# Filling the last key step of causal attention with the first work of what comes next, in a two-sequence macaron block

## The chip, the cores and the metric

One core of a Trainium2 chip runs the whole kernel. The metric is the device time of one execution in microseconds (us). The engines are named as in the profile: PE (TensorE matmul), DVE (VectorE), ACT (ScalarE), POOL (GpSimd), SP (SyncE, which issues the DMAs here). They run side by side, each takes its own instructions in order, and semaphores order them against each other.

## What is computed

```
# x: 2 sequences of 4096 rows, D = 256
x = x + 0.5 * ffn(layernorm(x))
x = x + attention(layernorm(x))
x = x + 0.5 * ffn(layernorm(x))

attention(x): q, k, v = x Wq^T + bq, x Wk^T + bk, x Wv^T + bv
              scores = |q k^T| / 16, causal, softmax over keys    # score times its own sign
              out = (weights v) Wo^T + bo
ffn(x):       x_mixed = mix[0]*x[s-1] + mix[1]*x[s] + mix[2]*x[s+1]
              h[p] = x_mixed W1[p] + b1[p]; path[p] = h[p] W2[p] + b2[p]       # 9 paths
              p* = argmax(tanh(x_mixed Wo1 + bo1) Wo2 + bo2)
              layernorm(x + path[p*]) * gamma + beta
```

## The kernel before

The rows are cut into 16 tiles of 512 (`NTT`), 8 for each sequence (`NT`). Three stages follow one another: `ffn(0)` over the 16 tiles, `attention(b)` for sequence 0 and then 1, `ffn(1)` over the 16 tiles. The stages exchange their rows through DRAM (`x1`, `x2`). Nearly every product is split into float16 high and low parts: three matmuls stand for one, and ACT makes the high part of an operand and DVE the low part.

**Attention.** The query weights are folded onto the keys, so a tile of normalised rows, transposed, serves as keys (`KT_hi`, `KT_lo`) and as the input of a query; the rows themselves serve as values (`KV_hi`, `KV_lo`). A step `j` treats the queries of tile `j` against key tiles `m` = 0 to `j`. One block is 128 keys by 512 queries: PE `scores` (6 matmuls), ACT `absolute`, DVE `score_max`; and, once the maximum of the row is known, DVE `shifted`, ACT `probability` (an exponential and a copy), DVE `p_low`, PE `values` (6 matmuls). The blocks of step `j`'s values go beside the scores of step `j+1`; a block of the last step, `j` = 7, has no scores beside it. `group` walks over the four blocks of one key tile and calls a function `beside(i)` behind block `i`; this is where other work is put among the blocks. At the end of a step `weighted` (ACT) and `weighted_low` (DVE) take the sums out of PSUM, `output` (PE, then DVE) multiplies them with the folded output weight and adds the residual, and `output_sums` (DVE) takes the row statistics for the next layernorm.

**The seam between the sequences.** On PE, DVE, ACT and POOL, `attention` is the body of a hardware loop over `b` (`Fori`). Behind the last step it first finishes step 7's output, then starts over. The first five key tiles (`EARLY`) of the next sequence are loaded during step 7 (`load_first`, SP), but what is done with them waits: DVE takes their statistics (`first_stats`, L738), tile 0 ahead of the last output and tiles 1 to 4 behind it; POOL makes scale and shift (`first_scales`, L627); ACT and DVE normalise the rows (`key_rows`, L1274, L935); PE transposes them (`keys`, L1580); ACT and DVE copy the transposes out (`keyT_high` L1295, `keyT_low` L944); PE multiplies the first two queries (`query`, L1590) and ACT and DVE copy them out (`q_high` L1305, `q_low` L954). Then come the scores of step 0's only key tile and of step 1's first.

**The seam to the last stage.** PE, ACT and POOL wait at `attention_over` (L240) until the last output's sums are done. `ffn(1)` then runs turn by turn, each turn working on several tiles at different depths: `normalised` (ACT, L1132) and `transposed` (PE L1475, ACT L1149) five turns ahead, the mix (`middle` on ACT, `mixed_before`, `mixed_behind`, `mixed_low` on DVE, `x_high` on ACT) three ahead, `hidden` and `route` behind that, `path` and `result` last. `path(t, 0)` waits for `result(t-1)`, which is the first thing that DVE does in a turn, behind the previous turn's `result_added`.

**Space.** Three large buffers are used by all stages in turn. `R1` holds the ring of scores and also `X` and the transposed rows `nT`; `R2` holds keys and values, and in the feed-forward stage `hb`, `hm`, `mask`, `xm`; `R3` holds queries, probabilities and `U`, and there the normalised rows. PSUM banks 0 to 3 are scores, 4 and 5 the sums of the values, 6 and 7 serve everything else.

Of the kernel before, what the change touches and what calls it, by code (L numbers as in the profile page):

```python
# [49 lines left out]
def macaron(nc, x, Wq, bq, Wk, bk, Wv, bv, Wo, bo, mix, W1, b1, W2, b2, Wo1, bo1, Wo2, bo2,  # L50
# [11 lines left out]
    with ctx:  # L62
# [42 lines left out]
        N = R3[:, :]  # L105
        hb = f2.take(2 * TT)
        hm = f2.take((HC + 1) * TT)
        hhi = f2.take(2 * HC * TT, F16)
        hlo = f2.take(2 * HC * TT, F16)
        mask = f2.take(2 * HC * TT, F16)  # L110
        xm = f2.take(DC * TT)
        xhi = f2.take(XBUF * DC * TT, F16)
        xlo = f2.take(XBUF * DC * TT, F16)
        square = f2.take(SUB * D, BF16)
# [114 lines left out]
        x2_sums = sem("x2_sums")  # L229
# [9 lines left out]

        def attention_over(eng):  # L240

            wait_apart(eng, x2_sums, SUB * NTT)
# [54 lines left out]

        def over_steps(eng, step):

            for j in range(3):  # L300
                step(j)
            with eng.Fori(3, NT - 3) as j:
                step(j)
            for j in range(NT - 3, NT):
                step(j)

        def over_pairs(eng, j, pair):

            if isinstance(j, int) and j < 2:
                return  # L310
            pair(0)
            if not is_int(j, 2):
                with eng.Fori(1, j - 1) as m:
                    pair(m)
# [7 lines left out]
        def on(t):  # L322
            return 0 <= t < NTT

# [62 lines left out]
        def _(sp):  # L387
# [37 lines left out]
            def ffn(ph, src, dst):  # L425
# [3 lines left out]
                def spread(t):  # L429
# [9 lines left out]
                    sp.wait_ge(edges_set, ph + 1)  # L439
# [14 lines left out]
                for t in range(NT) if ph == 0 else range(EARLY, NT):  # L454
                    load_rows(t)
                    if t == 2 and ph == 0:
# [19 lines left out]
            def attention(b):  # L476
# [33 lines left out]
                load_residual(NT - 2, xr_beside)  # L510
                store(NT - 3)
                sp.wait_ge(xr_in, 16 * (b * NT + NT - 1))
                load_residual(NT - 1)

                first = (x1_t, (b + 1) * NT) if b + 1 < B else (x2_t, 0)
                sp.wait_ge(pv_done, blocks(sp, b, NT - 1, 0) + SUB)
                load_first(*first, range(EARLY - 1))
                store(NT - 2, xr_beside)
                sp.wait_ge(pv_done, blocks(sp, b, NT - 1, 1) + SUB)
                load_first(*first, range(EARLY - 1, EARLY))  # L520
                store(NT - 1)
# [9 lines left out]
        def _(pool):  # L531
# [71 lines left out]
            def attention(b):  # L603
# [14 lines left out]
                pool.wait_ge(x1_done, NTT)  # L618
                pool.wait_ge(pv_done, b * BLOCKS + SUB)
                for t in range(EARLY):  # L620
                    key_low(t)
                for t in range(EARLY, NT):
                    key_scale(t, FIRST_SET)
                    key_low(t)
                first_scales(b + 1, range(EARLY))
# [12 lines left out]
            with pool.Fori(0, B) as b:  # L638
                attention(b)
            attention_over(pool)  # L640
# [3 lines left out]
        def _(dve):  # L644
# [93 lines left out]
            def first_stats(n, tiles):  # L738

                for t in tiles:  # L740
                    dve.wait_ge(f_in[t], 16 * n + 16)
                    row_sums(X, t * SUB * D, FIRST_SET + t, f_stat)
                    row_moments(FIRST_SET + t, f_stat, f_var, n * EARLY + t + 1)

            def ffn(ph):
                nT_v = nT.rearrange("p (c s) -> p c s", c=DC)
                v.memset(nT_v[:, :, 0:1], 0.0)
                v.memset(nT_v[:, :, S + 1:S + 2], 0.0)
# [3 lines left out]
                dve.wait_ge(edges_set, ph + 1)  # L752
# [23 lines left out]
                def mixed_before(t, c):  # L776

                    dve.wait_ge(xa_done, DC * use(ph, t) + c + 1)
                    v.scalar_tensor_tensor(out=cols(xm, c * TT, TT), in0=cols(nT, c * NTC + t % NT * TT, TT),
                                           scalar=kmix[:, c, 0:1], in1=cols(xm, c * TT, TT), op0=ALU.mult, op1=ALU.add)\  # L780
                        .then_inc(mix_part, 1)

                def mixed_behind(t, c):
                    if t % NT < NT - 1:
                        dve.wait_ge(nT_done, use(ph, t) + 2)
                    dve.wait_ge(mix_part, DC * use(ph, t) + c + 1)
                    v.scalar_tensor_tensor(out=cols(xm, c * TT, TT), in0=cols(nT, c * NTC + t % NT * TT + 2, TT),
                                           scalar=kmix[:, c, 2:3], in1=cols(xm, c * TT, TT), op0=ALU.mult, op1=ALU.add)\
                        .then_inc(mix_done, 1)

                def mixed_low(t):
                    at = use(ph, t) % XBUF * DC * TT
                    dve.wait_ge(xhi_done, use(ph, t) + 1)
                    v.tensor_tensor(cols(xlo, at, DC * TT), xm, cols(xhi, at, DC * TT), ALU.subtract)\  # L794
                        .then_inc(xlo_done, 1)

# [16 lines left out]
                def result_added(t):  # L813
# [3 lines left out]
                    v.tensor_tensor(n_rows(t), n_rows(t), x_rows(t), ALU.add).then_inc(x1_done, 1)  # L817

# [44 lines left out]
                def turn(t):  # L863
                    here, choice, mix, last = on(t + HIDDEN), on(t + ROUTE), on(t + MIX), on(t - 1)
# [7 lines left out]
                    if mix:  # L872
                        mixed_before(t + MIX, 0)
                    if choice:
                        route(t + ROUTE, 1)
                    if mix:
                        mixed_before(t + MIX, 1)
                    if choice:
                        route(t + ROUTE, 2)
                    if mix:  # L880
                        mixed_behind(t + MIX, 0)
                    if choice:
                        route(t + ROUTE, 3)
                    if mix:
                        mixed_behind(t + MIX, 1)
# [14 lines left out]
                    if mix:  # L900
                        mixed_low(t + MIX)
# [5 lines left out]
                    elif first_of(ph, t):  # L907
                        first_stats(0, first_of(ph, t))
# [16 lines left out]
            def attention(b):  # L925
                def key_stats(t, i):
# [8 lines left out]
                def key_rows(t):  # L935
# [841 lines left out]
```

## Time and profile before

| | us |
|---|---|
| median of 3 runs | 1474.88 (1474.14 to 1475.48) |
| the profiled execution | 1474.2 |
| its span, first to last instruction | 1472.4 |
| PE busy | 1342.4 (91%) |
| DVE busy | 1186.2 (81%) |
| ACT busy | 925.2 (63%) |
| POOL busy | 312.9 (21%) |
| granted TensorE clock, mean over the span | 0.975 |

Busy time is the union of an engine's instructions. The span begins 1.8 us short of the execution's whole time; the median of the runs is 0.7 us above the profiled execution. The stages follow each other: `ffn(0)` to about 303 us, sequence 0 to about 740 us, sequence 1 to about 1180 us, then `ffn(1)`.

### The profile page before, as it was taken

To read this page: it belongs to the slowest core of one execution; us is meant where nothing else is said; L and a number is where in the kernel's file an instruction comes from. 1 tells how busy PE (TensorE), PEld (TensorE's weight loads), DVE (VectorE), ACT (ScalarE), POOL (GpSimd) and SP (SyncE) were. 2 spreads that over 40 slices of the span, in tenths; PEclk is the share of its full clock that TensorE was granted. 3 is DMA by queue.
4 is the path that set the end of the run, shared out by engine and by line. 5 is a ranking of instruction groups with operands and counts; after the bars stand their busy time and mean duration, and the time that the engine had idled before them with its cause. 6 is when DMAs were issued, how large, how long until landed. Compare 5 with 4: busy or idle time off the path is not lost.

```text
span 1472.4 us, 26024 instructions
## 1 busy us (share of the span) xinstructions
PE 1342.4 (91%) x7700; PEld 777.0 (53%) x7700; DVE 1186.2 (81%) x2346; ACT 925.2 (63%) x1717; POOL 312.9 (21%) x359
## 2 busy tenths in 40 slices
PE   3999999959999999998968999999998959999995
PEld 2577766734455454544334455454544336777764
DVE  5999998866787787778866788777778857989986
ACT  5676766266666767666755666766666766776641
POOL 2255553531001000000040101000000023555422
PEclk9999999979999999999979999999999969999998
DMA  5143433210010000103010010000103021333321
GB/s 156 51 124 108 119 97 102 82 65 1 29 44 16 28 29 0 44 0 115 1 45 1 29 44 16 28 29 1 44 0 115 1 74 50 108 104 108 91 78 58
DMA packets 86994, 82.27 MB, mean 56 GB/s; under 512 B 8539, under 2 KB 86884, under 8 KB 86884
## 3 DMA queue, kind: packets, MB, share of 16 engines
q1 hardware_dynamic: 86884, 80.91, 18.3%
q8 instruction: 56, 0.92, 0.3%
q14 instruction: 54, 0.44, 0.1%
HBM read 55.43 MB, written 25.46 MB: 55 GB/s over the span
## 4 chain that ended last, share of the span: by engine, by line
PE 72%; DVE 11%; issue 9%; ACT 5%; POOL 2%; DVEq 0%; DMA 0%; ACTq 0%; POOLq 0%; SPq 0%
PE PS L1434 64%; PE PS L1442 2%; PE PS L1530 2%; PE PS L1503 1%; DVE R L987 1%; ACT R L1285 1%; DVE x_st L1007 1%; DVE R L981 1%; DVE st L725 1%; POOL R L583 1%; ACT R L1322 1%; ACT R L1326 1%; PE PS L1512 1%; DVE R L809 1%; POOL y_rstd L573 1%
## 5 line engine op out<-in xcount | busy, mean ns | idle before, releaser
L1434 PE MATMUL PS<-R 128*128 128x512 f16 (+3 forms) x3456 | 715.3, 362 | 30.9 <-DVE R L987 21.0
L1434 PEld LDWEIGHTS PS<-R 128*128 128x128 f16 (+1 forms) x3456 | 326.1, 98 | 390.8 <-DVE R L987 35.1
L987 DVE TENSOR_TENSOR R<-R 128x512 f16<-128x512 f32 (+3 forms) x288 | 188.5, 655 | 91.4 <-ACT R L1326 89.8
L1313 ACT ACTIVATE R<-PS 128x512 f32 (+5 forms) x288 | 160.0, 558 | 160.4 <-PE PS L1434 159.4
L1322 ACT ACTIVATE R<-R 128x512 f32 (+4 forms) x288 | 169.6, 589 | 51.3 <-DVE R L981 49.8
L1434 PE MATMUL PS<-R,w_hi 128*128 128x512 f16 x640 | 197.0, 390 | 4.3 <-DVE R L794 4.3
L1434 PE MATMUL PS<-w_hi,R 128*128 128x256 f16 x1024 | 187.7, 273 | 4.5 <-DVE R L800 4.5
L1326 ACT ACTIVATE R<-R 128x512 f16<-128x512 f32 (+3 forms) x288 | 171.1, 594 | 26.4
L981 DVE TENSOR_TENSOR R<-R,max_row 128x512 f32 (+4 forms) x288 | 187.0, 649 | 0.3
L550 POOL TENSOR_SCALAR veps<-mv 128x4 f32<-128x4 f32 x48 | 13.4, 279 | 793.3 <-DVE mv L732 649.5
L975 DVE TENSOR_TENSOR run_max<-run_max,R 128x512 f32<-128x512 f32 (+3 forms) x272 | 173.9, 639 | 9.1 <-DVE run_max L975 1.7
L1434 PE MATMUL PS<-w_lo,R 128*128 128x256 f16 x512 | 139.6, 273 | 0.0
L1434 PE MATMUL PS<-R,w_lo 128*128 128x512 f16 x320 | 124.6, 389 | 0.0
L854 DVE SCALAR_TENSOR_TENSOR R<-PS,b1c,R 128x512 f32<-128x512 f32 x128 | 93.5, 742 | 37.4 <-PE PS L1434 36.7
L1434 PEld LDWEIGHTS PS<-w_hi,R 128*128 128x128 f16 x1024 | 100.2, 98 | 31.0 <-DVE R L800 7.3
L1442 PE MATMUL PS<-ident,R 128*128 128x128 f32 x384 | 60.3, 306 | 51.4 <-ACT R L1145 30.2
L1434 PEld LDWEIGHTS PS<-R,w_hi 128*128 128x128 f16 x640 | 61.2, 104 | 53.4 <-issue 6.7
L1203 ACT ACTIVATE R<-R 128x256 bf16<-128x256 f32 x128 | 51.6, 404 | 55.9 <-DVE R L800 55.9
L1442 PEld LDWEIGHTS PS<-ident,R 128*128 128x128 f32 x384 | 50.9, 159 | 58.8 <-issue 23.5
L860 DVE TENSOR_TENSOR R<-R 128x1024 f16<-128x1024 f32 x64 | 77.8, 1215 | 0.0
L1151 ACT ACTIVATE R<-PS 128x1024 f32<-128x1024 f32 x32 | 32.8, 1025 | 69.9 <-PE PS L1442 69.7
L615 POOL TENSOR_TENSOR R<-R 128x1024 f16<-128x1024 f32 x16 | 33.9, 2132 | 200.1 <-ACT R L1292 200.1
(121 smaller groups left out, 1782.4 us busy)
## 6 DMA issues: line engine op xcount, KB each, us to landing
R<-x_scratch SPq DMA_DIRECT2D x48, 512.0 KB, 4.5
x_scratch<-R SPq DMA_DIRECT2D x32, 512.0 KB, 3.1
R<-oh_scratch SPq DMA_DIRECT2D x32, 320.0 KB
R<-in_L_attn_x SPq DMA_DIRECT2D x16, 512.0 KB, 4.9
R<-oh_scratch SPq DMA_DIRECT2D x32, 256.0 KB
out<-R SPq DMA_DIRECT2D x16, 512.0 KB, 3.1
R<-in_L_ffn_W SPq DMA_DIRECT2D x2, 288.0 KB
R<-in_L_ffn_W SPq DMA_DIRECT2D x1, 512.0 KB
```

Of the source, the lines that this page charges most:

```text
L615: g.tensor_tensor(cols(KV_lo, t * SUB * D, SUB * D), rows_in[t], cols(KV_hi, t * SUB * D, SUB * D), ALU.subtract).then_inc(a_lo, 1)
L854: v.scalar_tensor_tensor(out=at, in0=ps_h[:, h_bank[g, c], :], scalar=b1c[:, c:c + 1], in1=chunk(mask, t, c), op0=ALU.add, op1=ALU.mult).t ...
L860: v.tensor_tensor(chunk(hlo, t, c, n), masked_chunk(t, c, n), chunk(hhi, t, c, n), ALU.subtract)\
L975: v.tensor_tensor(run_max[:, lo:], run_max[:, lo:], cols(ring, at, TT - lo), ALU.max)\
L981: v.tensor_tensor(cols(ring, at, TT - lo), cols(ring, at, TT - lo), max_row[:, lo:], ALU.subtract)\
L987: v.tensor_tensor(p_lo[:, i * TT + lo:(i + 1) * TT], pf[:, (i % 2) * TT + lo:(i % 2 + 1) * TT], p_hi[:, i * TT + lo:(i + 1) * TT], ALU.sub ...
L1203: ins = a.activation(cols(square, u * D, D), cols(n_rows(t), u * D, D), ACT.Square, accum_out=y_sq[:, u:u + 1])
L1313: a.activation(cols(ring, ring_m + i * TT + lo, TT - lo), ps_s[:, i, lo:], ACT.Abs, scale=1.0 / (QS * XS * D ** 0.5)).then_inc(abs_done, 1)
L1322: a.activation(p, cols(ring, ring_n + i * TT + lo, TT - lo), ACT.Exp)\
L1326: a.activation(p_hi[:, i * TT + lo:(i + 1) * TT], p, ACT.Copy).then_inc(phi_done, 1)
L1434: ins = t_.matmul(dst, w, xx, start=start and n == 0, stop=stop and n == last, skip_group_check=skip)
L1442: ins = t_.transpose(dst[:, u * P:(u + 1) * P], cols(rows, u * D + c * P, P), ident[:, :])
```

## The change

- The last step's key tiles are written out one by one (no inner loop), and `following(m, i)` is called behind block `i` of key tile `m`. In sequence 0 it is `next_keys`: rows, transposes and copies of the next sequence's key tiles 0 to 2 and its first two queries. In sequence 1 it is `next_tiles`: `normalised` and `transposed` of the last stage's tiles 0 and 1.
- The loop over `b` is a Python loop: the code of the two sequences stands one behind the other. Sequence 1 begins with the scores of its first key tile, and the last output of sequence 0, key tiles 3 and 4 and that group's maxima go among each other.
- The statistics of the next sequence's first tiles are no longer taken at the seam: `added_sums` takes them in `ffn(0)`, in turns 9 to 13, and `first_moments` makes mean and variance in step 6. The first tiles of the last stage use the sums that attention had already stored.
- `attention_over` is gone; the last output uses PSUM banks 4 and 5, and the `R2` areas are laid out in another order, so that the last stage's first parts overlay what is free.
- On SP `load_first` moves ahead of two stores and a residual load, and the last stage's tiles 5 to 7 are loaded at the end of sequence 1.

```diff
 # DVE
-            def first_stats(n, tiles):        # statistics of the first tiles at each seam
+            def first_stats(tiles):           # ... now of sequence 0 alone, within ffn(0)
...
+            def first_moments(n, t):
+                if n < B:
+                    tile = n * NT + t
+                    dve.wait_ge(x1_sums, (n - 1) * EARLY + t + 1)
+                else:
+                    tile = t
+                    dve.wait_ge(x2_sums, SUB * (t + 1))
+                for u in range(SUB):
+                    ins = v.bn_aggr(mv[:, FIRST_SET + t, u, :], sums_at(tile, u))
+                ins.then_inc(f_var, 1)
...
+                def added_sums(t):
+                    dve.wait_ge(x1_done, t + 1)
+                    for u in range(SUB):
+                        ins = v.bn_stats(sums_at(t, u), cols(n_rows(t), u * D, D))
+                    ins.then_inc(x1_sums, 1)
...
                     if last:
                         result_added(t - 1)
+                        if ph == 0 and 0 <= t - 1 - NT < EARLY:
+                            added_sums(t - 1)
...
+                def next_keys(m, i):
+                    if m == 3 and i < SUB:
+                        key_row(2, i, b + 1)
+                    if m == 4 and 2 <= i < SUB:
+                        ahead_key_low(0, i - 2)
+                    if m == 5 and 2 <= i < SUB:
+                        ahead_key_low(1, i - 2)
+                    if m == 6 and i < DC:
+                        q_low(0, i, b + 1)
+                    if m == 6 and 2 <= i < SUB:
+                        ahead_key_low(2, i - 2)
+                    if m == NT - 1 and 3 <= i <= SUB:
+                        q_low(1, i - 3, b + 1)
+                def next_tiles(m, i):
+                    if m == 5 and i == 0:
+                        set_beginnings()
+                        dve.wait_ge(edges_set, 3)
...
+                        if is_int(j, NT - 2):         # first_pair of step 6
+                            first_moments(b + 1, i)
...
+                else:                                 # b == 1, in place of the opening of b == 0
+                    maxima = superblock(0, 0, True)
+                    weighted_low(-1)
+                    for i in range(2):
+                        score_max(*maxima[i])
+                    output(s_last, 0)
+                    output(s_last, 1)
+                    for c in range(DC):
+                        keyT_low(AHEAD_KEYS, c, LATE_BANK)
+                    score_max(*maxima[2])
+                    output(s_last, 2)
+                    score_max(*maxima[3])
+                    output(s_last, 3)
+                    key_rows(AHEAD_KEYS + 1)
+                    for c in range(DC):
+                        keyT_low(AHEAD_KEYS + 1, c, LATE_BANK)
+                    for u in range(SUB):
+                        output_sums(s_last, u, xr)
                 over_steps(dve, step)
-                first_stats(b + 1, range(1))
-                weighted_low(NT - 1)              # and the outputs, their sums, and
-                first_stats(b + 1, range(1, EARLY))
...
-            with dve.Fori(0, B) as b:             # the same on ACT, PE and POOL
+            for b in range(B):
                 attention(b)
 # ACT
+                def next_keys(m, i):
+                    if 2 <= m < 4:
+                        key_row(m - 2, i, b + 1)
+                    if m == 4 and i < DC:
+                        keyT_high(0, i, ahead_key_bank(0), b + 1)
+                    if m == 5 and i < DC:
+                        keyT_high(1, i, ahead_key_bank(1), b + 1)
+                    if m == 5 and i >= 2:
+                        q_high(0, i - 2, b + 1)
+                    if m == 6 and i < DC:
+                        keyT_high(2, i, ahead_key_bank(2), b + 1)
+                    if m == NT - 1 and 1 <= i <= DC:
+                        q_high(1, i - 1, b + 1)
+                def next_tiles(m, i):
+                    if m == 3 and i == 0:
+                        normalised(1, 0)
+                    if m == 4 and i == 0:
+                        normalised(1, 1)
+                    if m == 5 and i == 0:
+                        transposed(1, 0)
+                    if m == 6 and i == 0:
+                        transposed(1, 1)
...
+                else:
+                    weighted(-1)
+                    group(None, (0, 0, True), None, lambda i: None)
+                    absolute(SUB - 1, True, blocks(act, b, 0, 0), ring_at(act, 0, 0))
+                    for u in range(SUB):
+                        key_row(AHEAD_KEYS, u)
+                    key_high(0)
+                    keysT_late(AHEAD_KEYS)
+                    key_high(1)
+                    keysT_late(AHEAD_KEYS + 1)
+                    for t in range(2, EARLY):
+                        key_high(t)
 # PE
+                def next_keys(m, i):
+                    if m == 3 and i < DC:
+                        pe.wait_ge(abs_done, (b + 1) * BLOCKS + SUB)
+                        keys(0, i, ahead_key_bank(0) , b + 1)
+                    if m == 4 and i < DC:
+                        keys(1, i, ahead_key_bank(1), b + 1)
+                    if m == 5 and i < DC:
+                        if i == 0:
+                            keys_wait(0, b + 1)
+                            pe.wait_ge(x2_done, SUB * (b * NT + NT - 1))
+                        query(0, (b + 1) * SPARE, i)
+                    if m == 5 and i >= 2:
+                        keys(2, i - 2, ahead_key_bank(2), b + 1)
+                    if m == 6 and i >= 2:
+                        if i == 2:
+                            keys_wait(1, b + 1)
+                        query(1, (b + 1) * SPARE + 1, i - 2)
+                def next_tiles(m, i):
+                    if m == 4 and i == 0:
+                        pe.wait_ge(x2_done, SUB * (b * NT + NT - 1))
+                        transposed(1, 0)
+                    if m == 5 and i == 2:
+                        transposed(1, 1)
...
+                else:
+                    keys_wait(AHEAD_KEYS - 1)
+                    group((0, 0, True), None, lambda i: None)
+                    for u in range(2):
+                        output(b * NT - 1, b * SPARE + 2, u)
+                    for c in range(DC):
+                        keys(AHEAD_KEYS, c, LATE_BANK)
+                    for u in range(2, SUB):
+                        output(b * NT - 1, b * SPARE + 2, u)
+                    keys_wait(AHEAD_KEYS)
+                    for c in range(DC):
+                        keys(AHEAD_KEYS + 1, c, LATE_BANK)
                 group((1, 0, False), None, lambda i: None)
                 over_steps(pe, step)
-            attention_over(pe)                    # and on ACT and POOL
```

## Rows read from the trace of the kernel before

**Rows 1.** Timeline of PE at the first seam: start, us, operation, idle before
```profile
699.96 31.79 PE L1434 MATMUL PS<-R 128*128 128x512 f16 x144
734.21 0.28 PE L1434 MATMUL PS<-wvo_hi,R 128*128 128x257 f16 x1 [2.46 <-DVE R L993]
...
737.12 0.27 PE L1434 MATMUL PS<-wvo_hi,R 128*128 128x257 f16 x1
740.53 1.09 PE L1442 MATMUL PS<-ident,R 128*128 128x128 f32 x8 [3.14 <-issue]
...
762.56 5.12 PE L1434 MATMUL PS<-R 128*128 128x512 f16 x24 [1.95 <-DVE R L947]
...
768.40 5.34 PE L1434 MATMUL PS<-R 128*128 128x512 f16 x24
773.58 0.60 PE L1660 MATMUL PS<-ident,run_max 128*128 128x128 f32 x4
```

**Rows 2.** Windows of the first seam: us, busy by engine, granted clock, DMA
```profile
731.75:773.60 41.85, 26.80 (x138) 15.29 (x138) 26.16 (x80) 22.63 (x39) 17.70 (x34) 0.80 0.12 40
...
763.00:768.00 5.00, 5.00 (x28) 2.83 (x27) 1.35 (x4) 1.70 (x4) 1.49 (x1) 0.66 0.00 0
```

**Rows 3.** Chain of waits within sequence 0's last step
```profile
702.82 2.76 PE PS L1434 x12
...
705.72 2.76 PE PS L1434 x12
...
720.12 5.43 PE PS L1434 x24
```

**Rows 4.** Timeline of PE, ACT and DVE at the second seam
```profile
1149.66 22.51 PE L1434 MATMUL PS<-R 128*128 128x512 f16 x105
...
1195.07 1.03 PE L1434 MATMUL PS<-R,w_hi 128*128 128x512 f16 x2 [0.65 <-DVE R L794]
...
1179.85 2.07 ACT L1145 ACTIVATE R<-R,shift,rstd 128x256 f32<-128x256 f32 x4 [6.54 <-DVE x_st L1007]
...
1189.92 1.41 DVE L779 SCALAR_TENSOR_TENSOR R<-R,kmix 128x512 f32<-128x512 f32 x2 [1.26 <-ACT R L1159]
```

**Rows 5.** Timeline of ACT: the last step and the first seam
```profile
723.42 0.63 ACT L1322 ACTIVATE R<-R 128x512 f32<-128x512 f32 x1 [0.18 <-DVE R L981]
724.13 0.63 ACT L1326 ACTIVATE R<-R 128x512 f16<-128x512 f32 x1
...
734.95 2.07 ACT L1285 ACTIVATE R<-R,key_shift,key_rstd 128x256 f32<-128x256 f32 x4 [2.05 <-POOL key_shift L634]
741.22 1.08 ACT L1298 ACTIVATE R<-PS 128x512 f16<-128x512 f32 x2 [4.19 <-PE PS L1442]
...
769.13 2.95 ACT L1292 ACTIVATE R<-R 128x1024 f16<-128x1024 f32 x3
```

**Rows 6.** Timeline of DVE at the first seam
```profile
730.45 1.40 DVE L725 BATCH_NORM_STATS2 st<-R 128x6 f32<-128x256 f32 x4
732.00 0.38 DVE L732 BATCH_NORM_AGGREGATE mv<-st 128x2 f32<-128x6 f32 x4
...
749.48 1.29 DVE L947 TENSOR_TENSOR R<-PS,R 128x512 f16<-128x512 f32 x2 [2.88 <-ACT R L1298]
750.68 1.37 DVE L940 TENSOR_SCALAR R<-R,key_rstd,key_shift 128x256 f32<-128x256 f32 x4
```

**Rows 7.** Window of two turns' length in the first feed-forward stage
```profile
165.00:180.00 15.00, 15.00 (x105) 10.74 (x104) 14.88 (x30) 10.51 (x21) 8.26 (x7) 1.00 0.34 99
```

**Rows 8.** Timeline in the first stage, turns 9 to 13: DVE's result, PE's paths
```profile
210.84 1.22 DVE L800 SCALAR_TENSOR_TENSOR R<-PS,R 128x1024 f32<-128x1024 f32 x1
...
212.11 0.28 PE L1434 MATMUL PS<-w_hi,R 128*128 128x256 f16 x1
245.64 0.28 PE L1434 MATMUL PS<-w_hi,R 128*128 128x256 f16 x1 [1.81 <-DVE R L800]
262.03 0.28 PE L1434 MATMUL PS<-w_hi,R 128*128 128x256 f16 x1 [1.10 <-DVE R L800]
```

More of the change, by code:

```diff
@@ L311, in over_pairs @@
             pair(0)
-            if not is_int(j, 2):
+            if is_int(j, NT - 1):
+                for m in range(1, j - 1):
+                    pair(m)
+            elif not is_int(j, 2):
                 with eng.Fori(1, j - 1) as m:
@@ L323, in on, with rows_on, mix_on @@
             return 0 <= t < NTT
+        def rows_on(ph, t):
+            return on(t) and not (ph == 1 and t < AHEAD_ROWS)
+        def mix_on(ph, t):
+            return on(t)
         def x_rows(t):
@@ L510, in attention @@
                 load_residual(NT - 2, xr_beside)
+                first = (x1_t, (b + 1) * NT) if b + 1 < B else (x2_t, 0)
+                sp.wait_ge(pv_done, blocks(sp, b, NT - 1, 0) + SUB)
+                load_first(*first, range(EARLY - 1))
                 store(NT - 3)
@@ L513, in attention @@
                 load_residual(NT - 1)
[L515 to L518, printed above, removed]
                 sp.wait_ge(pv_done, blocks(sp, b, NT - 1, 1) + SUB)
                 load_first(*first, range(EARLY - 1, EARLY))
+                store(NT - 2, xr_beside)
+                if b == B - 1:
+                    sp.wait_ge(pv_done, blocks(sp, b, NT - 1, 2) + SUB)
+                    for t in range(EARLY, NT):
+                        sp.dma_start(rows4(x_rows(t)), dram_tile(x2_t, t)).then_inc(x_in[t % NT], 16)
                 store(NT - 1)
@@ L749, in ffn, with set_beginnings @@
+            nT_edges = nT.rearrange("p (c s) -> p c s", c=DC)
+            def set_beginnings():
+                v.memset(nT_edges[:, :, 0:1], 0.0)
                 v.memset(hb[0:DM, :], XS * WS)
@@ L863, in turn @@
                 def turn(t):
-                    here, choice, mix, last = on(t + HIDDEN), on(t + ROUTE), on(t + MIX), on(t - 1)
+                    here, choice, mix, last = on(t + HIDDEN), on(t + ROUTE), mix_on(ph, t + MIX), on(t - 1)
                     rows = on(t + STATS) and not early(ph, t + STATS)
@@ new lines, in _, with normalised @@
+            nT_v = nT.rearrange("p (c s) -> p c s", c=DC)
+            def normalised(ph, t):
+                g, i = use(ph, t), rows_set(ph, t)
+                if early(ph, t):
+                    act.wait_ge(f_shift, B * EARLY + t + 1)
+                    act.wait_ge(f_in[t], 16 * (B + 1))
+                else:
+                    act.wait_ge(n_shift, counted(ph, t) + 1)
+                if ph == 1 and not early(ph, t):
+                    act.wait_ge(x_in[t % NT], 16 * loads(ph, t))
+                if t >= NT:
+                    act.wait_ge(stored, 16 * (g - NT + 1))
+                elif ph == 1 and t == EARLY:
+                    act.wait_ge(x2_stored, 16 * NTT + 1)
+                for u in range(SUB):
+                    ins = a.activation(cols(n_rows(t), u * D, D), cols(x_rows(t), u * D, D), ACT.Identity,
+                                       bias=shift[:, i, u:u + 1], scale=rstd[:, i, u:u + 1])
+                ins.then_inc(n_done, 1)
@@ L1242, in turn @@
                 def turn(t):
-                    here, choice, mix, last = on(t + HIDDEN), on(t + ROUTE), on(t + MIX), on(t - 1)
+                    here, choice, mix, last = on(t + HIDDEN), on(t + ROUTE), mix_on(ph, t + MIX), on(t - 1)
                     if ph == 0 and t == -MIX:
@@ new lines, in transposed, with hidden @@
+            def transposed(ph, t):
+                g = use(ph, t)
+                pe.wait_ge(n_done, g + 1)
+                if g >= 1:
+                    pe.wait_ge(nT_done, g)
+                for c in range(DC):
+                    ins = transpose_rows(ps_n[:, c, :], n_rows(t), c)
+                ins.then_inc(nT_psum, 1)
+            def hidden(ph, t, c):
+                g = use(ph, t)
+                if c == 0:
+                    pe.wait_ge(xlo_done, g + 1)
+                before = h_before[g, c]
+                if before and before[1] == 0:
+                    pe.wait_ge(hb_done, before[0] + 1)
+                elif before:
+                    pe.wait_ge(hm_done, HC * before[0] + before[1] + 1)
+                x_at = g % XBUF * DC * TT
+                split_product(ps_h[:, h_bank[g, c], :],
+                              [((w1_hi[:, d, c * P:(c + 1) * P], w1_lo[:, d, c * P:(c + 1) * P]),
+                                (cols(xhi, x_at + d * TT, TT), cols(xlo, x_at + d * TT, TT)))
+                               for d in range(DC)], True, True).then_inc(h_psum if c else h0_psum, 1)
```

395 lines of the change are left out of this document (206 added, 189 removed).

## The prediction

> **What bounds the kernel now.** I read the page's slices first, then the windows around the two seams, then the timelines of PE, ACT and DVE there, and last the first feed-forward stage, since the change puts work there too.
>
> At the first seam PE ends the last values of sequence 0 at 699.96 + 31.79 = 731.75 and starts step 0 of sequence 1, the transposes of the maxima, at 773.58 [rows 1]: 41.8 us, of which PE is busy 26.8 at a granted clock of 0.80 on average [rows 2]. So no engine is the bound there; a chain is: sums out of PSUM, outputs, statistics on DVE, scales on POOL, rows on ACT, transposes, copies, queries, scores. At the second seam the last values end at 1149.66 + 22.51 = 1172.17 and the first `hidden` product starts at 1195.07: 22.9 us [rows 4].
>
> Within the last step three engines are close together. A block's six matmuls take 5.34 / 4 = 1.3 us on PE [rows 1]; ACT's exponential and copy take 0.63 each, 1.26, and ACT waits 0.18 ahead of one exponential [rows 5]. The chain moves by 2.90 us for two blocks in the inner loop (702.82 to 705.72), 1.45 each, and by 5.43 for four written out, 1.36 each [rows 3]. So what is put between the blocks finds only 0.1 to 0.2 us of room in each.
>
> In the first feed-forward stage PE is busy 15.00 of 15 us and DVE 14.88 [rows 7]: DVE has no room either.
>
> **The change, part by part.** T is the end of the last values, before and after.
>
> *Opening of sequence 1: from 41.8 to 20 us behind T.* Scores of the first key tile: four blocks of falling width, 2.5 / 4 of 5.34 = 3.3 us [rows 1], so ACT has the last absolute value at T+3.8. The sums are ready for the outputs at T+2.5, as before [rows 1], and outputs 0 and 1 fit beside. ACT normalises tile 3 in 2.07 (T+5.9), PE transposes it in 1.0 (T+6.9), ACT copies the value rows of tile 0 and the two transposes, 1.08, to T+8.0; DVE's low parts, 0.64 each, end at T+8.7 [rows 1, 5, 6]. Then DVE has in its queue two narrow maxima (under 0.64 each) and two outputs (3.2 us for four on PE and DVE together, so about 0.7 each), to T+11.3, and only then tile 4's rows, 1.37: T+12.7. PE, which waits for them with the second group of scores behind, transposes to T+13.7 and does that group in 5.34: T+19.0. ACT meanwhile makes two copies of tile 4 (1.08) and three of value rows (2.95), to T+17.5, and its first three absolute values to T+19. I add 1 us because the clock fell to 0.66 from 763 to 768 behind a pause of 1.95 us [rows 1, 2], and here PE pauses for about 4 us ahead of tile 4. T+20, so 21.8 saved. SP's loads move ahead and are not late: in the old order tiles 0 to 4 were there long before DVE took them. Bounds: T+17 (DVE's chain shorter by its two outputs, no clock dip) to T+26 (tile 4's transposes and the second group at half clock, 6.3 us more).
>
> *Step 7 of sequence 0: 8.5 us longer.* ACT gets 8 row operations (2 x 2.07) and 10 copies (0.54 each): 9.5 us. PE gets 24 transposes (3 x 1.04) and 24 matmuls (5.2): 8.3. DVE gets 4 row operations (1.37) and 10 low parts (0.64): 7.8 [rows 1, 5, 6]; `q_low` is taken as long as `keyT_low`, the nearest row. Key tiles 2 and 3 are ACT's: 4 x 1.26 + 2.07 = 7.1 against 5.8 now, so 1.3 each; tile 4 adds 0.4. In tiles 5 and 6 PE has 4 x 1.28 + 2.6 + 1.0 = 8.7 and 4 x 1.28 + 2.6 = 7.7. ACT waits for the queries behind it. So these tiles take 16.4 in place of 8 x 1.4 = 11.2, and the diagonal's 3.2 stay. Sum 5.2 + 3.0 = 8.2, and 0.3 for DVE's operations ahead of `shifted`. Bounds: 5.9 (ACT's 9.5 less 24 x 0.15 of room) to 25.6 (all three added up, nothing beside anything).
>
> *Opening of the last stage: 9.9 us earlier.* Before, `normalised`, transposes and copy of tiles 0 and 1 lay between the last sums (1179.85) and the mix (1189.92); from the mix to `hidden` it is 5.15 [rows 4]. After, the mix follows DVE's sums at T+7.7, with a small memset 0.2: T+7.9 + 5.15 = T+13.0 against T+22.9. Tile 2's rows and transposes lie beside DVE's outputs. What follows `hidden` hangs on it as before.
>
> *Step 7 of sequence 1: 3.8 us longer.* ACT gets twice 2.07 and twice a copy of 1024 columns (2.95 / 3 = 1.0): 6.2 [rows 5], in four lumps. Behind a lump DVE has run ahead, and ACT then goes at its own 1.26 instead of 1.45: over the 16 blocks of tiles 3 to 6 that is 16 x 1.26 + 6.2 = 26.4 against 23.2, 3.2 more. I add 0.6 because it will not reach 1.26 everywhere. PE's two sets of transposes (1.04 each) lie in its waits for ACT. Bounds: 2.5 to 8.3 (all added).
>
> *Statistics in `ffn(0)`: 5.6 us lost.* `added_sums` puts four BN_STATS, 1.40 [rows 6], between `result_added` and the next `result`, five times. PE waits for that `result`: in turn 12 for 1.81 us, in turn 13 for 1.10, and in turn 10 its path starts at 212.11, as the `result` ends at 212.06 [rows 8]. Turn 14 stands the same way. Only between turns 10 and 11, where DVE takes no input sums any more, is there room. So 4 x 1.40. Bounds: 4.2 to 7.0. This speaks against the change: the seam pays, a full stage is charged.
>
> *Small parts.* `first_moments` puts 5 x 0.38 [rows 6] on DVE in step 6 of both sequences, where DVE also takes sums; PE has two products in a block there, so most is covered; uncovered it costs 3.8, I take 1.0. Taking the statistics off the seam (five times 1.40 and 0.38) and the loop's return (3.14 us of "issue" on PE [rows 1]) are within the 41.8 and not counted again. The other waits that SP, POOL and PE get or lose are on things that are ready earlier.
>
> **The sum.** (21.8 - 8.5) + (9.9 - 3.8) - 5.6 - 1.0 = 12.8 us saved. The profiled execution has 1474.2: 1461.4; its median stands 0.7 higher: 1462.
>
> **Rivals.**
> - *The moved work does not overlap at all (slower).* Place: step 7. Each added instruction lies on the loop DVE, ACT, DVE, PE. Price: 25.6 and 8.3 in place of 8.5 and 3.8: 12.8 - 17.1 - 4.5 = -8.8, so 1484. For it: blocks have only 0.1 to 0.2 us of room. Against: ACT's, PE's and DVE's pieces mostly stand in different blocks or run at once. It decides from 25 us of lengthening in both steps together; I have 12.3.
> - *The clock stays at its lower level through the opening.* Tile 4's transposes and the second group at 1.2 GHz cost 6.3 more, 5.3 beyond my 1.0: 1467. For it: the dip at 763 to 768 [rows 2]. Against: PE here has 3.3 us of scores and the outputs right behind dense work, and ACT's copies hold step 0 back to T+19 anyway. The Trainium skill (TensorE: Matmul & The Clock Gate, "Why this matters for your kernels") says that a pause between bursts of matmuls brings the half clock back; the trace agrees with its 0.66. By that rule alone this rival would be the forecast.
> - *More is saved.* ACT alone sets step 7 (5.9 and 2.5), the statistics cost 4.2 and the opening needs T+19: 1.0 + 2.6 + 1.3 + 1.4 = 6.3 more, so 1456; with T+17 1454.
> - *Part of the overlap fails.* Lengthening of 20 to 25 us in both steps: 1470 to 1475, no change worth the name.
>
> **Chances.** About 0.2%, 3 us, is what a measurement of this kernel tells from no change. Forecast (1457 to 1465): 0.52. More saved (1450 to 1457): 0.20. Clock (1465 to 1470): 0.14. Part of the overlap fails: 0.07. Slower rival: 0.07. Faster: the first three and a little of the fourth, 0.87; same 0.06; slower 0.07. The range 1453 to 1471 leaves out the slower rival, half of the fourth and a part of the second.
>
> **What would show it.** Step 0's transposes of the maxima about 20 us behind the last values, with a pause of PE of about 4 us ahead of the last transposes; step 7 of sequence 0 longer by 8 to 9 us, PE dense in key tiles 5 and 6 and ACT in 2 and 3; `hidden` of tile 0 about 13 us behind the last values of sequence 1; turns 9 to 13 of `ffn(0)` longer by 5 to 6 us in all, PE waiting there for `result`. I am wrong if step 7 grows by the sum of all engines, if `ffn(0)` hides its sums, or if the opening is held by something that I have as ready, such as POOL's low parts of the values or the stores on SP.

## The result and the profile after

Six runs of each kernel: before 1475.7 us (1474.14 to 1476.59), after 1469.3 (1467.11 to 1469.94), ratio 0.9955 with a 95% interval of 0.9942 to 0.9967. So 6.4 us were saved where 12.8 were forecast. Measured again later (a0 below), the same two kernels gave 0.9953 (0.9937 to 0.9970).

The profiled execution took 1467.11, the fastest of the six; its span is 1465.3, 7.1 below the 1472.4 of before. PE is busy 1339.6, DVE 1178.7, ACT 923.4, POOL 326.1; nothing in these totals tells of the change. The following lengths, from one landmark in the timelines to the next, do. "Step 0" and "step 7" stand for their transposes of the maxima on PE, "`weighted`" for ACT's first instruction behind a sequence's last values (0.1 behind T).

| stretch | before | after | saved | forecast |
|---|---|---|---|---|
| start to step 0 of sequence 0 (`ffn(0)`) | 333.1 | 341.2 | -8.1 | -5.6 |
| to its step 7 | 345.5 | 346.0 | -0.5 | -0.5 |
| step 7 to `weighted` | 53.3 | 61.9 | -8.7 | -8.5 |
| `weighted` to step 0 of sequence 1 | 41.7 | 22.7 | 19.0 | 21.8 |
| to its step 7 | 345.4 | 345.9 | -0.5 | -0.5 |
| step 7 to `weighted` | 53.3 | 58.4 | -5.1 | -3.8 |
| `weighted` to `hidden` of the last stage | 22.8 | 12.4 | 10.4 | 9.9 |
| to the end of the span | 277.3 | 276.7 | 0.6 | 0 |

The saved lengths add up to 7.1. Two of the eight rows miss the forecast by more than 2 us: `ffn(0)` and the opening of sequence 1.

First `ffn(0)`. The timeline of PE after (start, us, operation, in brackets the idle time before and what ended it) answers to [rows 8]:

```profile
213.55 0.28 PE L1606 MATMUL PS<-w_hi,R 128*128 128x256 f16 x1 [1.44 <-DVE R L843]
...
248.83 0.28 PE L1606 MATMUL PS<-w_hi,R 128*128 128x256 f16 x1 [3.57 <-DVE R L843]
...
268.33 0.28 PE L1606 MATMUL PS<-w_hi,R 128*128 128x256 f16 x1 [2.54 <-DVE R L843]
...
285.90 0.28 PE L1606 MATMUL PS<-w_hi,R 128*128 128x256 f16 x1 [1.37 <-DVE R L843]
```

L843 is `result`. PE's waits for it grew in four turns, 10, 12, 13 and 14: by 1.44, by 3.57 - 1.81 = 1.76, by 2.54 - 1.10 = 1.44 and by 1.37, together 6.0. Behind the longest of them something is added. The windows of that turn, `result` to `result`, before (first) and after; the columns are PE, PEld, DVE, ACT and POOL busy, granted clock, DMA share and GB/s:

```profile
244.37:260.75 16.38, 15.11 (x102) 10.54 (x102) 15.44 (x32) 9.42 (x21) 8.44 (x9) 1.00 0.36 103
```

```profile
247.56:267.07 19.51, 16.96 (x102) 11.07 (x102) 16.93 (x36) 9.42 (x21) 8.61 (x9) 0.91 0.28 81
...
248.80:255.00 6.20, 6.17 (x35) 3.71 (x36) 5.18 (x12) 1.75 (x9) 4.32 (x3) 0.72 0.25 81
```

The turn is 3.1 us longer, DVE's work in it only 1.5. PE has the same 102 matmuls and is busy 1.85 longer: the granted clock, 1.00 over the whole turn in the kernel before, is 0.72 in the 6.2 us behind the wait of 3.57 (the last of these windows). The chain of waits has the same 30 matmuls in it, before (first) and after:

```profile
245.64 4.09 PE PS L1434 x30
```

```profile
248.83 5.77 PE PS L1606 x30
```

So the pause costs its own length and 1.7 us more. Turn 9's `result` stands at 194.5 us in both kernels; from there on it falls back step by step (turn 10: 210.84, after 212.28), and the last one of the stage is 7.7 us late (302.07, after 309.74): the waits' 6.0 and these 1.7.

Now the first seam. The timeline of PE, ACT, DVE and POOL after answers to [rows 1, 5, 6]:

```profile
745.70 6.68 PE L1606 MATMUL PS<-R 128*128 128x512 f16 x48
...
754.71 1.09 PE L1614 MATMUL PS<-ident,R 128*128 128x128 f32 x8 [1.01 <-ACT R L1393]
763.37 1.94 PE L1614 MATMUL PS<-ident,R 128*128 128x128 f32 x8 [6.25 <-DVE R L995]
765.10 6.92 PE L1606 MATMUL PS<-R 128*128 128x512 f16 x24
771.86 0.60 PE L1866 MATMUL PS<-ident,run_max 128*128 128x128 f32 x4
...
749.16 1.02 ACT L1461 ACTIVATE R<-PS 128x1024 f16<-128x1024 f32 x1 [2.06 <-PE PS L1606]
...
757.99 2.23 DVE L1035 TENSOR_TENSOR run_max<-run_max,R 128x256 f32<-128x256 f32 x1
...
761.85 1.37 DVE L995 TENSOR_SCALAR R<-R,key_rstd,key_shift 128x256 f32<-128x256 f32 x4
...
755.69 4.25 POOL L640 TENSOR_TENSOR R<-R 128x1024 f16<-128x1024 f32 x2 [115.82 <-ACT R L1416]
```

The chain is the one that was forecast: PE pauses ahead of the transposes of tile 4, which wait for DVE's rows (L995). Two things in it are slower. One of DVE's maxima took 2.23 us, beside POOL's low parts of the values (L640, `key_low`); a wider one of 128 x 384, shortly before, took 0.56. And behind the pause of 6.25 the clock is low:

```profile
764.00:768.00 4.00, 4.00 (x14) 2.11 (x13) 2.70 (x6) 3.25 (x5) 1.03 (x1) 0.50 0.00 0
```

0.50 is the lower of the two levels, 1.2 GHz. The eight transposes take 1.94 in place of 1.09, and step 0 follows 22.7 us behind `weighted`.

Third, the last steps and the second seam, PE and ACT after, which answer to [rows 3, 4]:

```profile
711.60 1.47 PE L1606 MATMUL PS<-R 128*128 128x512 f16 x6 [0.27 <-DVE R L1047]
...
1147.44 5.54 PE L1606 MATMUL PS<-R 128*128 128x512 f16 x24 [1.74 <-DVE R L1047]
...
1160.39 4.33 PE L1606 MATMUL PS<-R 128*128 128x512 f16 x18 [1.48 <-DVE R L1047]
...
1188.57 1.03 PE L1606 MATMUL PS<-R,w_hi 128*128 128x512 f16 x2 [5.97 <-DVE R L801]
...
1176.20 1.02 ACT L1461 ACTIVATE R<-PS 128x1024 f16<-128x1024 f32 x1 [1.52 <-PE PS L1606]
```

In step 7 of sequence 0 PE waits a quarter of a microsecond ahead of most blocks in key tiles 2 to 4, as at 711.60 (not where transposes of the next keys stand ahead of the block), and is dense in 5 and 6. In step 7 of sequence 1 it waits 1.7 and 1.5 us behind ACT's lumps (`normalised`, `transposed`). `hidden` follows 12.4 behind `weighted`.

### The profile page after: what moved, and what is told of

Read it like the earlier page. It is cut to its first block, busy times and chain, and to the rows that moved or that the text cites. A ratio compares the mean times of both kernels' runs of the same rounds, so it can differ in the third digit from the quotient of the medians.

```text
span 1465.3 us, 24657 instructions
## 1 busy us (share of the span) xinstructions
PE 1339.6 (91%) x7700; PEld 776.1 (53%) x7700; DVE 1178.7 (80%) x2326; ACT 923.4 (63%) x1717; POOL 326.1 (22%) x359
## 3 DMA queue, kind: packets, MB, share of 16 engines
q1 hardware_dynamic: 86884, 80.91, 18.3%
## 4 chain that ended last, share of the span: by engine, by line
PE 65%; DVE 14%; issue 9%; ACT 7%; POOL 2%; DMA 1%; DVEq 0%; ACTq 0%; POOLq 0%; SPq 0%
PE PS L1606 59%; DVE R L1047 2%; PE PS L1614 2%; DVE R L1041 2%; PE PS L1704 2%; ACT R L1450 2%; PE PS L1675 2%; ACT R L1454 2%; DVE x_st L1069 1%; DVE run_max L1035 1%; ACT R L1409 1%; POOL R L608 1%; DVE R L852 1%; DVE st L751 1%; DMA R<-in_L_attn_x 1%
## 5 line engine op out<-in xcount | busy, mean ns | idle before, releaser
L1450 ACT ACTIVATE R<-R 128x512 f32<-128x512 f32 (+4 forms) x288 | 169.7, 589 | 50.7 <-DVE R L1041 49.9
L1041 DVE TENSOR_TENSOR R<-R,max_row 128x512 f32<-128x512 f32 (+4 forms) x288 | 186.8, 648 | 0.5 <-ACT max_row L1514 0.5
L575 POOL TENSOR_SCALAR veps<-mv 128x4 f32<-128x4 f32 x48 | 16.4, 343 | 658.8 <-issue 376.6
L1606 PEld LDWEIGHTS PS<-w_hi,R 128*128 128x128 f16 x1024 | 100.3, 98 | 37.3 <-DVE R L843 13.4
L640 POOL TENSOR_TENSOR R<-R 128x1024 f16<-128x1024 f32 x16 | 34.2, 2153 | 308.5 <-ACT R L1416 308.5
L1317 ACT ACTIVATE R<-R 128x256 bf16<-128x256 f32 x128 | 51.6, 404 | 61.9 <-DVE R L843 61.9
L608 POOL TENSOR_TENSOR R<-R,beta_b 128x1024 f32<-128x1024 f32 x32 | 75.3, 2353 | 4.9 <-DVE R L901 4.7
```

Source lines behind the costliest of these rows:

```text
L608: g.tensor_tensor(rows4(x_rows(t)), rows4(x_rows(t)), beta_b[:, :].unsqueeze(1).to_broadcast([P, SUB, D]), ALU.add).then_inc(xb_done, 1)
L1041: v.tensor_tensor(cols(ring, at, TT - lo), cols(ring, at, TT - lo), max_row[:, lo:], ALU.subtract)\
L1317: ins = a.activation(cols(square, u * D, D), cols(n_rows(t), u * D, D), ACT.Square, accum_out=y_sq[:, u:u + 1])
L1450: a.activation(p, cols(ring, ring_n + i * TT + lo, TT - lo), ACT.Exp)\
L1606: ins = t_.matmul(dst, w, xx, start=start and n == 0, stop=stop and n == last, skip_group_check=skip)
```

## The experiments

The theory: the mechanism is the forecast one, and half of the gain is lost in two places, in `ffn(0)` because `added_sums` stands where DVE has no room (and the pause that it makes on PE lowers the clock), and in the opening because of POOL and the clock. The rivals: the statistics cost the same wherever they stand, as DVE is full; and the opening is bound by the chain of data whatever POOL and the clock do. A further question is whether the second seam's fill, whose row in the table is near its forecast, is what brings the gain there.

**The unchanged kernel again (a0).** It was run on the same chip as e4, e6 and e7, without an edit.

> The changed kernel itself once more, beside the kernels of this call: 1467 to 1470, ratio to the kernel before 0.9945 to 0.9965 by every theory.

1470.08 us against 1476.14, ratio 0.9953 (0.9937 to 0.9970). From turn 9's `result` to the stage's last one it took 117.0 us here, 115.25 in the first profile and 107.54 before. Here turn 13 has a stretch of lower clock as well as turn 12:

```profile
249.56:268.89 19.33, 16.78 (x102) 11.25 (x102) 16.93 (x36) 9.42 (x21) 8.61 (x9) 0.91 0.29 82
268.89:288.15 19.26, 17.88 (x100) 12.11 (x100) 13.59 (x32) 4.89 (x12) 7.75 (x9) 0.91 0.31 86
```

In the first profile turn 13 took 17.57 us at 1.00, behind the same wait of 2.54. Four of the kernels below (e2, e3, e5, e6) leave the first stage as it is, and took 116.2 to 116.5. So the statistics cost 7.7 to 9.5 us in six executions.

**The sums in another place of the turn, one turn later (e1).**

```
                             input_sum(t + STATS, u)
+                    if ph == 0 and 0 <= t - 2 - NT < EARLY:
+                        added_sums(t - 2)
...
                         result_added(t - 1)
-                        if ph == 0 and 0 <= t - 1 - NT < EARLY:
-                            added_sums(t - 1)
```

> The five sets of statistics of the first stage move from behind result_added to the place one turn later, between the second and the third masked product, where the stage before had its input sums and where DVE waits 0.8 to 2.2 us for PE. Theory (the sums delay the next turn's result on DVE, PE waits for that result, and the longest of these waits also takes the clock down): the first stage loses 7.7 us in the changed kernel and at most 2 here, so about 1463. Rival (the first stage is longer for another reason, the new layout of the buffers or the new code): still about 7 us lost, 1469.

1461.41 us, ratio 0.9911 (0.9895 to 0.9928): below the whole interval of after. The window of turn 12 in this kernel:

```profile
245.14:261.96 16.82, 15.29 (x102) 10.54 (x102) 16.66 (x37) 9.48 (x21) 8.46 (x9) 1.00 0.34 100
```

DVE does 16.66 of work in a turn of 16.82, with the sums in it and the clock at 1.00; before it was 15.44 in 16.38. Turn 9's `result` to the last takes 108.2 us, 0.7 more than before. The three kernels below that have the sums in this place too give 0.7 (e7) and twice 2.1 (e8, e9). PE's wait for `result` in turn 12 is 2.15 us in all four; e1 and e7 keep their clock at 1.00 behind it, while in e8 and e9 the turn has 0.91 and takes 18.1. DVE had room, then, but not behind `result_added`: what stands there holds the next `result`, for which PE waits; in the other place the sums fill what DVE had left idle. The rival that they cost the same anywhere falls, at 2.1 too.

**PE kept busy in the pause of turn 12 (e4).** Unused matmuls are added; nothing is left out.

```
+                    if ph == 0 and t == FOLD + 1:
...
+                        for n in range(14):
+                            t_.matmul(ps_n[:, n % DC, :], w1_hi[:, 0, 0:P], cols(xhi, x_at, TT),
+                                      start=True, stop=True)
```

> PE does 14 additional matmuls of 512 columns in turn 12 of the first stage, ahead of the path that waits for the result, in the pause of 3.57 us; the statistics stay where the change put them. Theory (the pause takes the clock down and costs 1.7 us by itself): the 30 matmuls behind the pause take 4.1 us instead of 5.8, the first stage is 1.7 us shorter, 1467.6. Rival (the 5.8 us are something else, such as waits for masks): no change, 1469.

1466.88 us, 0.9939 (0.9922 to 0.9956), which overlaps with after: not told apart. The windows of turns 12 and 13, PE's waits for `result` in them, and the chain's 30 matmuls of turn 12:

```profile
247.96:265.80 17.84, 16.01 (x106) 10.65 (x104) 16.85 (x37) 9.42 (x21) 8.62 (x9) 1.00 0.31 89
265.80:285.05 19.25, 17.88 (x100) 12.10 (x100) 13.58 (x31) 4.89 (x12) 7.75 (x9) 0.91 0.31 87
```

```profile
249.24 0.28 PE L1606 MATMUL PS<-w_hi,R 128*128 128x256 f16 x1 [0.55 <-DVE R L843]
...
267.06 0.28 PE L1606 MATMUL PS<-w_hi,R 128*128 128x256 f16 x1 [2.54 <-DVE R L843]
```

```profile
249.24 4.09 PE PS L1606 x30
```

Turn 12 has its clock back and is 1.7 us shorter than in the first profile (17.84 against 19.51), and the 30 matmuls take 4.09 again. That shows that the clock was the surplus. In turn 13 the wait of 2.54 is followed by the lower clock (0.91, 19.25), as in a0 and e2 (19.26 and 19.25), which have no added matmuls; that the added ones brought it there is not shown. From turn 9's `result` to the last it takes 115.1 us, where the unchanged stage takes 115.25 to 117.0: what the remedy is worth is lost in that spread. Keeping the wait short, as e1 does, is worth more.

**POOL held back in the opening (e2).**

```
                 if b == 0:
                     pool.wait_ge(x1_done, NTT)
+                else:
+                    pool.wait_ge(a_rows[AHEAD_KEYS + 1], b + 1)
                 for t in range(EARLY):
                     key_low(t)
```

> POOL's low parts of sequence 1's value rows wait until DVE has made tile 4's rows. Theory (POOL's and DVE's two-operand work on the same memory slow each other: the maximum of 256 columns took 2.23 us beside a POOL subtraction, 0.42 without): that maximum goes back to 0.42, step 0's transposes come 21 us behind the last values instead of 22.8, about 1467.5. Rival (the maximum is slow because of what it waits for): still 2.2 us, 22.8 and 1469.

1466.42 us, 0.9950 (0.9933 to 0.9966): the total can't tell it from after. The timeline of DVE, POOL and PE can, as step 0 stands 22.2 to 22.9 us behind `weighted` in the five executions that leave the opening as it is:

```profile
759.29 0.42 DVE L1037 TENSOR_TENSOR run_max<-run_max,R 128x256 f32<-128x256 f32 x1
...
762.81 10.48 POOL L640 TENSOR_TENSOR R<-R 128x1024 f16<-128x1024 f32 x5 [121.32 <-DVE R L997]
...
762.87 1.40 PE L1616 MATMUL PS<-ident,R 128*128 128x128 f32 x8 [4.10 <-DVE R L997]
764.07 6.73 PE L1608 MATMUL PS<-R 128*128 128x512 f16 x24
770.63 0.60 PE L1868 MATMUL PS<-ident,run_max 128*128 128x128 f32 x4
```

The maximum takes 0.42 in place of 2.23, and step 0 follows 19.8 behind `weighted` (750.81) in place of 22.7. The pause is down to 4.10, about the forecast "about 4"; the group behind it still takes 6.73, at the lower clock.

**PE kept busy in the opening's pause (e3).** Again unused matmuls, 24 of them.

```
                     keys_wait(AHEAD_KEYS)
+                    for n in range(24):
+                        t_.matmul(PS[:, LATE_BANK + n % DC, :], cols(KT_hi, 0, P), cols(q_hi, 0, TT),
+                                  start=True, stop=True)
```

> PE does 24 additional matmuls of 512 columns, into a bank that is free then, during its pause of 6.3 us ahead of tile 4's transposes. Theory (the pause takes the clock to its lower level): the transposes take 1.0 instead of 1.94 and the second group of scores 5.3 instead of 6.9, so step 0 comes at 20.4 us behind the last values instead of 22.8: 1467. Rival (ACT's copies hold the opening, not PE): the matmuls are fast but step 0 comes at 22 or later, 1469.

1467.66 us, 0.9955 (0.9939 to 0.9972): again no difference in the total. PE's timeline:

```profile
759.11 5.35 PE L1969 MATMUL PS<-R 128*128 128x512 f16 x24 [0.34 <-DVE R L1007]
764.94 1.09 PE L1614 MATMUL PS<-ident,R 128*128 128x128 f32 x8 [0.48 <-DVE R L995]
765.87 5.34 PE L1606 MATMUL PS<-R 128*128 128x512 f16 x24
771.05 0.60 PE L1866 MATMUL PS<-ident,run_max 128*128 128x128 f32 x4
```

The transposes start 14.1 behind `weighted` (750.80), as after (14.2), but they take 1.09 and the group 5.34, and the granted clock from there to step 0 is 1.00. Step 0 is 20.25 behind `weighted`: the clock's price is 2.4.

**The group of scores ahead of the wait for key tile 4 (e5).** The edit on PE is shown; on ACT the group's absolute values move ahead of tile 4's copies in the same way.

```
+                    group((1, 0, False), None, lambda i: None)
                     keys_wait(AHEAD_KEYS)
                     for c in range(DC):
                         keys(AHEAD_KEYS + 1, c, LATE_BANK)
-                group((1, 0, False), None, lambda i: None)
+                if b == 0:
+                    group((1, 0, False), None, lambda i: None)
```

> PE does the second group of scores (step 1's first key tile) ahead of tile 4's transposes, and ACT takes three of its absolute values ahead of tile 4's copies: real work in PE's pause. Theory (the opening is a chain over DVE to tile 4's rows, and all that stands behind tile 4 on PE and ACT waits without need): step 0's first transposes at 16 us behind the last values instead of 22.8, of which ACT's three value copies take back about 3: 1465. Rival (step 0 needs the end of DVE's and ACT's queue anyway): at most 1 us gained, 1468 to 1469.

1464.97 us, 0.9934 (0.9918 to 0.9951); the interval overlaps with that of after. Useful matmuls lie in the pause now:

```profile
758.56 5.34 PE L1608 MATMUL PS<-R 128*128 128x512 f16 x24
764.99 1.06 PE L1616 MATMUL PS<-ident,R 128*128 128x128 f32 x8 [1.09 <-DVE R L995]
765.89 0.60 PE L1868 MATMUL PS<-ident,run_max 128*128 128x128 f32 x4
```

Step 0 is 15.1 behind `weighted` (750.76). Step 1 is the fairer mark, as more waits follow: it is 36.6 behind `weighted`, after 40.9.

**The second seam's fill taken out (e6).** `next_tiles` is emptied on DVE, ACT and PE, and the last stage does its first two tiles itself; the rest of the change stays.

```
                 def next_tiles(m, i):
+                    return
```

> The second seam's fill alone is undone: the last stage normalises and transposes its tiles 0 and 1 itself, behind sequence 1; all else as in the changed kernel (early loads, no wait for the last sums). Theory of the prediction (moved work costs 3.8 us in step 7 and saves up to 9.9 behind it): step 7 of sequence 1 is 4 us shorter, the first hidden product comes later, 1473 to 1475. Rival (the gain at this seam comes from the wait that was dropped and the earlier statistics, not from the fill): 1469 to 1470.

1469.90 us, 0.9952 (0.9935 to 0.9969), and after on the same chip 1470.08: no gain from the fill can be seen. Step 7 takes 52.1 us without it (58.4 with), `weighted` to `hidden` 17.5 (12.4 with, 22.8 before). ACT's groups of instructions in step 7 of sequence 1 (operation and count, busy us and mean ns, idle us before), after and then e6:

```profile
L1450 ACT ACTIVATE R<-R 128x512 f32<-128x512 f32 (+3 forms) x32 | 19.3, 602 | 7.6 <-DVE R L1041 7.6
L1258 ACT ACTIVATE R<-R,shift,rstd 128x256 f32<-128x256 f32 x8 | 4.1, 586 | 0.0
L1264 ACT ACTIVATE R<-PS 128x1024 f32<-128x1024 f32 x2 | 2.0, 1016 | 0.4 <-PE PS L1614 0.4
```

```profile
L1446 ACT ACTIVATE R<-R 128x512 f32<-128x512 f32 (+3 forms) x32 | 19.3, 603 | 7.4 <-DVE R L1040 7.2
```

The fill gives ACT 6.1 us, and its waits for DVE do not shrink (7.6 against 7.4): the step is longer by 6.3, the whole of it. And at the seam e6 has half of the head start (5.3 of 10.4) without the fill:

```profile
1172.66 1.02 ACT L1457 ACTIVATE R<-PS 128x1024 f16<-128x1024 f32 x1 [1.58 <-PE PS L1594]
1173.58 2.06 ACT L1254 ACTIVATE R<-R,shift,rstd 128x256 f32<-128x256 f32 x4
...
1190.13 1.03 PE L1594 MATMUL PS<-R,w_hi 128*128 128x512 f16 x2 [0.66 <-DVE R L801]
```

`normalised` stands right behind `weighted`, where before it waited 6.54 us for the sums [rows 4]. What lets it, by the code, is that the wait for the last output is gone and that tile 0's statistics are there; the two were not tried apart.

**e1, e2 and e5 together (e7).**

> The statistics in the later place, POOL's low parts later, and the second group of scores ahead of tile 4, together. Theory: the three act in different places and add up: 6 + 1.8 less what both opening edits share + 4, about 1458 to 1460, ratio to the kernel before 0.988 to 0.990. Rival (opening edits hide each other): 1462.

1457.81 us against 1476.14, ratio 0.9879 (0.9862 to 0.9895): it beats both kernels, after by 12.3 us on the same chip. PE's timeline has the end of the opening, with `weighted` at 741.49:

```profile
754.47 1.04 PE L1618 MATMUL PS<-ident,R 128*128 128x128 f32 x8
755.34 0.60 PE L1870 MATMUL PS<-ident,run_max 128*128 128x128 f32 x4
```

No pause is left ahead of the transposes; step 0 is 13.9 behind `weighted` and step 1 35.6.

**e7 without the second fill (e8), beside e7 again (e9).** The edit is that of e6.

> The three repairs of e7 (late sums in the slot behind the masked blocks, POOL held back, the group of four blocks ahead of the wait for key tile 4), with the second seam's fill taken out as in e6. By the prediction's reading (the fill brings 9.9 us earlier `hidden` for 3.8 us of a longer step 7) it is about 6 us slower than e7: 1463 to 1464. By the reading of e6 (the fill gains 5.1 us behind the last values and costs 6.3 in step 7, and about 1 us comes back behind the first `hidden`) it stands within 1.5 us of e7, 1456 to 1459; from step 7's first transposes to `weighted` 52 us instead of 58.4, and from there to `hidden` 17.5 to 18.5 instead of 13.7.

> The kernel of e7 once more, on the same chip as e8, so that the two can be compared: 1457 to 1459 by both readings.

Against 1477.37 us, e8 took 1457.07 (ratio 0.9872, 0.9853 to 0.9891) and e9 1457.59 (0.9869, 0.9851 to 0.9886). The timeline of e8:

```profile
1159.00 1.02 ACT L1459 ACTIVATE R<-PS 128x1024 f16<-128x1024 f32 x1 [1.58 <-PE PS L1598]
...
1177.78 1.03 PE L1598 MATMUL PS<-R,w_hi 128*128 128x512 f16 x2 [0.65 <-DVE R L803]
```

Step 7 starts at 1106.93: 52.1 us to `weighted`, and 18.8 to `hidden` (a little over the 17.5 to 18.5 expected), 70.9 in all; in e9 58.4 and 13.4, 71.8. The reading by which e8 would be 6 us slower falls: the fill brings no gain beside a kernel without the other losses either.

## Why the prediction was right in direction and wrong in size

- **Step 7 of sequence 0, 8.5 us: right.** 8.7 measured. PE waits in key tiles 2 to 4 and is dense in 5 and 6, as the prediction had it. The slower rival (17.1 us more in this step) fell; both steps together grew by 13.8, short of the 20 from which "part of the overlap fails" begins.
- **Small parts, 1.0: right.** From step 0 to step 7, with step 6 in it, each sequence is 0.5 longer.
- **Statistics in `ffn(0)`, 5.6 us: mis-sized.** The step "four times 1.40" was right as to the waits, 6.0 us on PE in the four turns named. It left out what a wait does to PE in a dense stage: 1.7 us of low clock in one turn, shown by the 30 matmuls of 5.77 against 4.09 and by e4. The prediction had priced the clock at the seam alone. The whole cost 7.7 to 9.5.
- **Opening of sequence 1, T+20: mis-sized, 22.7.** Tile 4's transposes were forecast from T+12.7 to T+13.7 and started 14.2 behind `weighted` and took 1.94. The maxima, "under 0.64 each", include one of 2.23: 1.8 us that e2 gives back (2.9 with the shorter dip behind it). The clock cost 2.4 (e3), of which 1.0 was allowed for. (1.8 and 1.4 are 3.2; the rest of the chain was some 0.4 faster than forecast.) The prediction named POOL's low parts among what could hold the opening, but as late data; they came as a neighbour that slows DVE. The Trainium skill (SBUF — State Buffer, "Who interferes with whom") says that a DVE instruction with both inputs in SBUF and a GpSimd instruction that reads SBUF block each other, the later one waiting for the earlier. The trace agrees: the maximum, which began at 757.99, ended at 760.22, just behind POOL's pair of instructions (759.94), and took 0.42 with POOL out of the way. One thing stays open: how much of the 19.0 us the fill brings, and how much the statistics and the loop's return that left the seam. No run takes the fill out here, as e6 does at the second seam.
- **The rival "the clock stays at its lower level": half true.** It is at 0.50 from 764 to 768, but costs 2.4 in place of 6.3.
- **Opening of the last stage and step 7 of sequence 1, 9.9 - 3.8 = 6.1 us: near in size (10.4 - 5.1 = 5.3), wrong in cause.** The step that failed is "behind a lump DVE has run ahead, and ACT then goes at its own 1.26". ACT's waits for DVE stay as they were (e6). The prediction measured its 3.2 us from the 1.45 of the inner loop. With the blocks written out and nothing between them (e6) the step takes 52.1 in place of 53.3, and the fill then costs 6.3. It brings 5.1 behind the step, and 5.3 come without it, from parts that the prediction gave no price of their own. So the fill alone is worth 5.1 - 6.3 = -1.2 where 6.1 was forecast, and that the two rows of the table still come near their forecasts is luck.

The forecast less what went missing: 12.8 - 2.5 (`ffn(0)`) - 2.8 (opening) - 0.8 (second seam) - 0.2 (step 7 of sequence 0) + 0.6 (behind `hidden`) = 7.1, the difference of the two spans; the medians have 6.4. The time lies within the range, but in the band that the prediction gave to the rival on the clock (1465 to 1470). That is luck: the clock in the opening is 1.4 of what went missing, and the larger parts are the first stage (2.5) and the slow maximum (1.8). What e1, e2 and e5 win back lies in the kernel's order of instructions, since e7 keeps both fills and saves 18.3.

## What to carry to other kernels

Price a piece of work by the link behind which it is put, not by how full the engine is: the same five sets of sums, on a DVE that was 94% busy in the turn shown (15.44 of 16.38), cost 7.7 to 9.5 us ahead of the instruction that PE waits for and 0.7 to 2.1 in another place of the turn. When work is moved into a seam, move the useful matmuls that need nothing new into the pause first, so that a wait doesn't also lower the clock. And ask what a fill replaces: try the change with the fill alone taken out, as what was dropped beside it may have brought the gain. Here that was done at the second seam alone.

## What was not expected of the hardware

- A wait of 3.57 us in a stage where PE had been at full clock for whole turns was followed by 6.2 us at a mean of 0.72. The length of a pause alone does not tell: in one and the same kernel a wait of 2.54 in turn 13 left the clock at 1.00 (first profile) and was followed by 0.91 for its turn (a0), and so it was with a wait of 2.15 in turn 12 (e7 and e9).
- A maximum of 128 x 256 took 2.23 us beside POOL and 0.42 without it.
